# An eight-core graph network kernel: the turning of set one's normalised features goes ahead of the last state's, and five spare products go

## The chip, the cores and the metric

The kernel runs on the eight cores of one Trainium2 chip. Each core takes 16 of the 128 graphs and runs the same program on them; nothing passes between cores. The time is that of the slowest core, in microseconds on the device: 233.15 us before the change, the median of 3 runs (232.85 to 233.47).

## The reference, cut to what matters

Four layers stand one behind another, each a residual on `x` with `h = relu(layernorm(x))` as its input. The change lies where the first ends and the second begins.

```
# layer 0: gated graph layer, three steps per set of graphs
for i in range(3):
    aggr = A^T @ (h @ weight[i])
    r, z = sigmoid(...), sigmoid(...)          # of aggr and h
    n = tanh(i_n + r * h_n)
    h = (1 - z) * n + z * h
x = x + h
# layer 1: additive attention
h  = relu(layernorm(x))
Wh = h @ W
e  = (Wh @ a1)[:, :, None] + (Wh @ a2)[:, None, :]
x  = x + elu(softmax(where(adj > 0, e, -9e15)) @ Wh)
# layer 2: the same with a leaky relu and a softmax over the other axis; layer 3: a transformer block
```

## The kernel before

**Tiling.** A core's 16 graphs are four sets (`SETS` = 4) of four graphs (`G` = 4). A set is a tile of 128 partitions by 512 columns, a graph 128 of its columns. Everything on even sets uses buffer 0 and on odd sets buffer 1 (`s = m % 2`), and so do the PSUM banks. `x_sb` holds the residual of all sets, nodes on the partitions; states and features lie turned, features on the partitions. "Turning" is four TensorE products of 128x128 against an identity, one for each graph.

**Stages.** The recurrent layer runs its 12 steps in the order of `ORDER`: two turns, three steps, two streams. The last step is number 11, of set 3. Then come eight additive slots: slots 0 to 3 are the first additive layer on sets 0 to 3, slots 4 to 7 the second. "Set one" in the first additive layer is norm number `SETS + 1` = 5.

**Order.** Every engine has its program written out by hand in `write_engines`, and an engine works strictly in that order. Semaphores tie the engines together. Around the change the orders are these.

- TensorE: `g.run()` ends with `candidate(11)` (line 397 into `bankB`). Then `a.score(0)` (lines 770 and 776, `bankC`), `a.make_wh(0)` (line 798, `bankE` and `bankG`), `g.stay_awake(SETS - 1, 5)` (line 237: five bf16 products of 128x512 into `bankD`, read by nobody), `g.to_nodes(SETS - 1)` (line 392: the last state into `bankB`), `g.to_features(SETS + 1)` (line 166: the z of set one into `bankD`). Then slot 1: `make_wh(1)` (`bankF`, `bankH`), `score(1)` (`bankD`), `turn_probs(0)` (line 810), `weigh(0)` (line 823, `bankA`), `turn_h(2)` (line 166, the z of set two into `bankC`).
- ScalarE: the tanh of step 11 (line 576), the table load for the exponential (line 853), `take_wh(0)` (line 864), `take_h(1)` (line 857, `hT` from `bankD`), `exponentials(0)` (line 886), `take_wh(1)`, `take_probs(0)` (line 893), `take_h(2)`.
- VectorE: after the gates of step 11 the `normalise` of set one (line 157), `gru_kept` (line 671), `gru_state` (line 677), `take_top(0)` (line 972), `row_bias(0)` (lines 980 and 982), `result(2)` and `result(3)` (line 614: the turned states into `x_sb`), then for set two the statistics (lines 122, 128, 132), `take_top(1)`, `normalise` (line 157).
- GpSimd: the product z times h of step 11 (line 703), then the inverse root of each set's variance (line 146, `norm_rstd`), which `normalise` waits for.

`to_features(5)` waits for the gate r of step 11 (`r_ready`, since `bankD` is its source) and for `norm.z_ready`. `to_nodes(3)` waits for `state_ready`. `stay_awake(3, 5)` waits for the same `r_ready`. `make_wh(1)` waits for `hT_ready`.

Of the kernel before, what the change touches and what calls it, by code (L numbers as in the profile page):

```python
# [13 lines left out]
SETS = GRAPHS // G  # L14
# [1898 lines left out]
def write_engines(nc, w, x_sb, adj, wt, gru, att, proj, attn, ffn):  # L1913
# [6 lines left out]
    with nc.Block() as block:  # L1920
        @block.sync
        def _(sp):
            gru.load(sp)
            rotations, results = attn.sync(sp, proj), ffn.sync(sp)
            for m in range(SETS):
                rotations.turn(m)
            for e in ffn.STORED:
                results.store(e)
            results.finish()
# [26 lines left out]
        @block.tensor  # L1956
        def _(pe):
            g, a, p, t, f = gru.tensor(pe), att.tensor(pe), proj.tensor(pe), attn.tensor(pe, proj), ffn.tensor(pe)
            g.run()
            pe.wait_ge(wt.scores_ready, 1)  # L1960
            a.score(0)
            a.make_wh(0)
            g.stay_awake(SETS - 1, 5)
            g.to_nodes(SETS - 1)
            g.to_features(SETS + 1)
            for slot in range(1, 2 * SETS):
                a.slot(slot, a.turn_h if slot < 2 * SETS - 1 else lambda _: p.turn_h(0))
            for slot in range(SETS - 2):
                p.queries(slot)
                p.keys(slot)  # L1970
                if slot == 0:
                    a.stay_awake(2 * SETS - 1)
                p.turn_h(slot + 1)
                if slot == 0:
                    a.weigh(2 * SETS - 1)
                p.values(slot)
                p.mask(slot)

            p.queries(SETS - 2)
            p.keys(SETS - 2)  # L1980
            p.values(SETS - 2)
            p.turn_h(SETS - 1)
            t.queries(0)
            p.mask(SETS - 2)
            p.queries(SETS - 1)
            p.keys(SETS - 1)
            t.queries(2)
            p.values(SETS - 1)
            t.queries(4)
            t.queries(6)  # L1990
            t.queries(8)
            p.mask(SETS - 1)
            t.turn_top(0)
            for n in range(ALL_UNITS + 1):
                if n % 2 == 0:
                    if n == 0:
                        t.first_scores()
                    elif n < ALL_UNITS:
                        t.scores(n, n + AHEAD)
                    if n > 0:  # L2000
                        t.weigh(n - 2)
                        t.weigh(n - 1)
                    if n >= 6 and n % 4 == 2:
                        t.turn_back((n - 6) // 4, range(2) if n <= LAST_SPLIT else range(PAIRS))
                    elif 6 < n <= LAST_SPLIT + 2:
                        t.turn_back((n - 8) // 4, range(2, PAIRS))
                if n == 20:
                    f.turn_ctx(0)
                if n == 22:
                    f.project_ctx(0)  # L2010
                    f.turn_ctx(1)
                if n == 24:
                    f.project_ctx(1)
                if n == 26:
                    f.turn_y(0)
                if n == 28:
                    f.turn_ctx(2)
                if n == 30:
                    f.project_ctx(2)
                    f.turn_y(1)  # L2020
            f.slot(0, meanwhile=lambda: t.turn_back(ALL_UNITS // 4 - 1))
            f.turn_ctx(SETS - 1)
            f.slot(1, meanwhile=lambda: f.project_ctx(SETS - 1))
            for slot in range(2, SETS):
                f.slot(slot)
# [118 lines left out]
```

## Time and profile before

| | before |
|---|---|
| median of 3 runs | 233.15 us (232.85 to 233.47) |
| the profiled execution, its own time | 233.5 us |
| its slowest core (core 2), first to last instruction | 231.7 us |
| the other seven cores | 230.0 to 231.0 us |
| TensorE busy | 205.1 us, 89% |
| VectorE busy | 186.6 us, 81% |
| ScalarE busy | 146.2 us, 63% |
| GpSimd busy | 72.9 us, 31% |

The profile is of one execution and of its slowest core. Its span stands 1.8 us below the execution's own time; the rest is the start and the end around the first and the last instruction. Times in rows are microseconds from the start of the span. A matmul's end is modelled: two that follow each other overlap in the records, so the distance between starts tells what one takes. A shape such as 128x512 is partitions by elements.

### The profile page before, as it was taken

What the parts mean: (1) busy time and instruction counts of PE and PEld (TensorE: products, weight loads), DVE (VectorE), ACT (ScalarE), POOL (GpSimd) and SP (SyncE); (2) the same over time, 40 slices, a digit from 0 to 9 for tenths busy, and PEclk for the clock granted to TensorE, in tenths of its full rate; (3) what the DMA queues carried; (4) which work ended last, traced back from release to release, by engine and by line L of the source; (5) the groups of instructions that cost most, each with busy time, mean ns of one, the idle gap of its engine ahead of it and who ended that gap; (6) DMA issues with size and microseconds to landing.
All of it is one profiled execution on the core that took longest, in us unless ns stands there. A gap on an engine that the chain in (4) does not pass through costs nothing.

```text
span 231.7 us, 5839 instructions; the slowest of 8 cores (230.0 to 231.7 us)
## 1 busy us (share of the span) xinstructions
PE 205.1 (89%) x2261; PEld 130.7 (56%) x2267; DVE 186.6 (81%) x561; ACT 146.2 (63%) x315; POOL 72.9 (31%) x72
## 2 busy tenths in 40 slices
PE   7898999989989887779899999979898999999960
PEld 3343544544445465558775666655555767876760
DVE  3879899898889895887988997866665689778883
ACT  4356458675665575888888777398445556556650
POOL 5213432542672703012221110199600120130262
PEclk9999999999999999999999999999999999999997
DMA  6980000000000000000000033120000000000112
GB/s 135 320 253 8 3 0 0 3 1 0 0 3 1 0 0 0 3 0 0 6 0 1 14 81 90 33 65 3 3 6 3 4 3 0 3 1 0 48 59 77
DMA packets 4395, 7.13 MB, mean 31 GB/s; under 512 B 656, under 2 KB 2576, under 8 KB 4240
## 3 DMA queue, kind: packets, MB, share of 16 engines
q1 hardware_dynamic: 4368, 6.76, 9.8%
q8 instruction: 18, 0.29, 0.6%
q14 instruction: 9, 0.07, 0.1%
HBM read 4.14 MB, written 1.05 MB: 22 GB/s over the span
## 4 chain that ended last, share of the span: by engine, by line
PE 52%; DVE 28%; ACT 8%; issue 7%; POOL 3%; DVEq 1%; POOLq 0%
PE bankG L1655 3%; PE bankA L232 3%; DVE norm_z L157 3%; DVE gru_state L677 3%; PE bankF L1418 3%; PE bankH L1655 2%; DVE norm_stats L122 2%; DVE gru_kept L671 2%; DVE h L157 2%; PE bankH L1429 2%; DVE attn_top L1463 2%; DVE gru_split L596 2%; PE bankA L1303 2%; DVE gru_split L594 2%; DVE x_sb L1010 1%
## 5 line engine op out<-in xcount | busy, mean ns | idle before, releaser
L146 POOL TENSOR_TENSOR norm_rstd<-norm_vareps,minus_half 128x4 f32<-128x4 f32 x16 | 16.3, 1020 | 50.1 <-DVE norm_vareps L132 50.1
L703 POOL TENSOR_TENSOR gru_zh<-gru_z,gru_state 128x512 f32<-128x512 f32 x8 | 10.2, 1269 | 21.9 <-ACT gru_z L567 21.9
L157 DVE TENSOR_SCALAR norm_z<-x_sb,norm_mv,norm_rstd 128x128 f32<-128x128 f32 x48 | 14.8, 372 | 0.5 <-POOL norm_rstd L146 0.5
L122 DVE BATCH_NORM_STATS2 norm_stats<-x_sb 128x6 f32<-128x128 f32 x64 | 13.9, 279 | 1.3 <-DMA x_sb<-in_x 1.0
L146 POOL TENSOR_TENSOR ffn_norm_rstd<-ffn_norm_vareps,minus_half 128x4 f32<-128x4 f32 x4 | 4.1, 1024 | 30.7 <-DVE ffn_norm_vareps L132 30.7
L1575 POOL TENSOR_TENSOR ffn_rstd<-ffn_vareps,minus_half 128x4 f32<-128x4 f32 (+1 forms) x5 | 4.9, 980 | 19.1 <-DVE ffn_vareps L1780 19.0
L1655 PE MATMUL bankG<-pack,ffn_hidden 128*128 128x128 f32 x80 | 10.0, 280 | 0.5 <-ACT ffn_hidden L1688 0.5
L562 ACT ACTIVATE gru_r<-bankD,b_rz 128x512 f32<-128x512 f32 x6 | 4.1, 687 | 9.9 <-PE bankD L397 9.9
L1655 PEld LDWEIGHTS bankG<-pack,ffn_hidden 128*128 128x128 f32 x80 | 9.6, 191 | 1.2 <-DVE ffn_y L1760 0.9
L1463 DVE TENSOR_REDUCE attn_top<-bankB 128x4 f32<-128x512 f32 x10 | 6.8, 684 | 4.1 <-PE bankG L1303 4.1
L1418 PE MATMUL bankF<-attn_probs,v 128*17 128x128 f32 x256 | 10.1, 276 | 0.0
L1110 POOL TENSOR_SCALAR h<-h 128x512 f32<-128x512 f32 x4 | 6.0, 1489 | 13.1 <-DVE attn_shift L1479 13.1
L1448 ACT ACTIVATE attn_probs<-bankE 128x512 f32<-128x512 f32 x10 | 6.0, 595 | 6.1 <-PE bankC L1310 5.6
L1448 ACT ACTIVATE attn_probs<-bankD 128x512 f32<-128x512 f32 x11 | 6.5, 595 | 4.7 <-PE bankE L1310 4.7
L1463 DVE TENSOR_REDUCE attn_top<-bankA 128x4 f32<-128x512 f32 x10 | 6.9, 685 | 3.1 <-PE bankB L1303 3.1
L1448 ACT ACTIVATE attn_probs<-bankC 128x512 f32<-128x512 f32 x11 | 6.6, 597 | 4.3 <-PE bankD L1310 3.0
L703 POOL TENSOR_TENSOR gru_zh<-gru_z,gru_first 128x512 f32<-128x512 f32 x4 | 5.1, 1270 | 13.2 <-ACT gru_z L567 13.2
L1303 PE MATMUL bankA<-k,q 32*128 32x128 f16 x120 | 8.7, 215 | 0.5 <-issue 0.5
L1310 PE MATMUL bankD<-q,k 32*128 32x256 f16 x66 | 9.2, 268 | 0.0
L677 DVE TENSOR_TENSOR gru_state<-gru_zh,gru_kept 128x512 f32<-128x512 f32 x12 | 9.0, 750 | 0.1
L1310 PE MATMUL bankC<-q,k 32*128 32x256 f16 x66 | 9.0, 268 | 0.0
L1303 PE MATMUL bankB<-k,q 32*128 32x128 f16 x120 | 8.7, 215 | 0.0
(399 smaller groups left out, 763.5 us busy)
## 6 DMA issues: line engine op xcount, KB each, us to landing
pack<-in_pack SPq DMA_DIRECT2D x1, 1030.5 KB, 10.0
x_sb<-in_x SPq DMA_DIRECT2D x4, 256.0 KB, 8.2
adj<-in_adj SPq DMA_DIRECT2D x4, 256.0 KB, 8.9
attn_turned<-barred SPq DMA_DIRECT2D x8, 96.0 KB, 2.2
out<-ffn_xo SPq DMA_DIRECT2D x3, 256.0 KB, 2.0
attn_turned<-barred SPq DMA_DIRECT2D x8, 64.0 KB, 2.7
wt_gru_pack<-in_gru_pack SPq DMA_DIRECT2D x1, 384.0 KB, 6.1
row_pack<-in_row_pack SPq DMA_DIRECT2D x1, 384.0 KB, 11.6
```

Of the source, the lines that this page charges most:

```text
L122: nc.vector.bn_stats(norm.stats[i % 2][:, g, :], x[:, graph(g)])
L146: nc.gpsimd.tensor_tensor(norm.rstd[s][:], norm.vareps[s][:], w["minus_half"][:], ALU.pow).then_inc(norm.rstd_ready, 1)
L157: nc.vector.tensor_scalar(z[:, graph(g)], x[:, graph(g)], norm.mv[s][:, g, 0:1], norm.rstd[s][:, g:g + 1], ALU.subtract, ALU.mult).then_in ...
L232: nc.tensor.matmul(fold_b[0][:], w["ident"][:], w["ident"][:].unsqueeze(1).broadcast_to([P, G, P]), start=True, stop=True)
L677: nc.vector.tensor_tensor(state[s][:], zh[s][:], kept[s][:], ALU.subtract).then_inc(state_ready, 1)
L703: nc.gpsimd.tensor_tensor(zh[s][:], z[s][:], h_of(k, s)[:], ALU.mult).then_inc(zh_ready, 1)
L1303: return nc.tensor.matmul(bank[:, out], q[m][rows, a, 2 * half + g, par], k[m][rows, b, graph(2 * half + g)], start=False, stop=last)
L1310: return nc.tensor.matmul(out.rearrange("p (r n) -> p r n", r=2), k[m][rows, b, graph(2 * half + g)], q[m][rows, a, 2 * half + g], start=F ...
L1418: inst = nc.tensor.matmul(o_b[32 * j:32 * j + HD + 1, graph(pair)], v[:, m * G + 2 * half + g, 2 * pair + par, :], probs[n % RING][:, grap ...
L1448: nc.scalar.activation(probs[n % RING][:], s2_b[n % RING][:], ACT.Exp).then_inc(probs_ready, 1)
L1463: nc.vector.reduce_max(top[m][:, pair, 4 * half:4 * half + 4], by_graph(query_bank(n)[:]), AX.X).then_inc(top_ready, 1)
L1655: inst = nc.tensor.matmul(out_bank(f, g)[:, graph(g)], hidden[s][:, b, graph(g)], w["Wff2_T"][:, b, :], start=first and b == 0 and g == gr ...
```

## The change

TensorE's program loses `g.stay_awake(SETS - 1, 5)`, and `g.to_features(SETS + 1)` stands ahead of `g.to_nodes(SETS - 1)`. The other engines' programs are the same.

```diff
             pe.wait_ge(wt.scores_ready, 1)
             a.score(0)
             a.make_wh(0)
-            g.stay_awake(SETS - 1, 5)
+            g.to_features(SETS + 1)
             g.to_nodes(SETS - 1)
-            g.to_features(SETS + 1)
             for slot in range(1, 2 * SETS):
                 a.slot(slot, a.turn_h if slot < 2 * SETS - 1 else lambda _: p.turn_h(0))
```

## Rows read from the trace of the kernel before

**Rows 1.** Page, section 2: granted TensorE clock in 40 slices, tenths of full speed.
```profile
PEclk9999999999999999999999999999999999999997
```

**Rows 2.** Chain that ended last, 82 to 91 us: start, us, what.
```profile
82.62 1.08 PE bankD L237 x5
83.70 0.44 PE bankB L392 x4
84.14 0.45 PE bankD L166 x4
...
84.61 0.61 ACT hT L857
...
85.35 0.69 PE bankF L798 x4
...
88.68 1.16 PE bankA L823 x8
89.84 0.45 PE bankC L166 x4
```

**Rows 3.** Timeline, ScalarE: start, us, engine, line, operation, out<-in, count, [idle before <- releaser].
```profile
83.05 0.38 ACT L864 ACTIVATE att_Wh<-bankG 128x260 f32<-128x260 f32 x1
...
84.61 0.60 ACT L857 ACTIVATE hT<-bankD 128x512 f32<-128x512 f32 x1 [1.19 <-PE bankD L166]
...
85.10 0.36 ACT L886 ACTIVATE att_probs<-bankC,att_bias 128x128 f32<-128x128 f32 x1
...
90.31 0.60 ACT L857 ACTIVATE hT<-bankC 128x512 f32<-128x512 f32 x1 [1.69 <-PE bankC L166]
```

**Rows 4.** Timeline, VectorE and GpSimd, 79 to 94 us.
```profile
79.68 2.08 DVE L157 TENSOR_SCALAR norm_z<-x_sb,norm_mv,norm_rstd 128x128 f32<-128x128 f32 x4
...
82.46 0.69 DVE L677 TENSOR_TENSOR gru_state<-gru_zh,gru_kept 128x512 f32<-128x512 f32 x1
...
83.99 0.16 DVE L982 TENSOR_TENSOR att_bias<-att_Wh,att_low 128x4 f32<-128x4 f32 x1
...
84.67 0.68 DVE L614 SCALAR_TENSOR_TENSOR x_sb<-bankB,x_sb 128x512 f32<-128x512 f32 x1
...
86.62 0.17 DVE L132 TENSOR_SCALAR norm_vareps<-norm_mv 128x4 f32<-128x4 f32 x1
...
86.94 1.03 POOL L146 TENSOR_TENSOR norm_rstd<-norm_vareps,minus_half 128x4 f32<-128x4 f32 x1 [6.02 <-DVE norm_vareps L132]
...
87.59 0.69 DVE L972 TENSOR_REDUCE att_top<-bankD 128x4 f32<-128x512 f32 x1 [0.80 <-PE bankD L776]
...
88.20 1.11 DVE L157 TENSOR_SCALAR norm_z<-x_sb,norm_mv,norm_rstd 128x128 f32<-128x128 f32 x4
...
93.30 0.69 DVE L972 TENSOR_REDUCE att_top<-bankC 128x4 f32<-128x512 f32 x1 [2.22 <-remote]
```

**Rows 5.** Timeline, later slots: a normalise that waited for its root, and a hidden one.
```profile
98.59 1.01 POOL L146 TENSOR_TENSOR norm_rstd<-norm_vareps,minus_half 128x4 f32<-128x4 f32 x1 [6.36 <-DVE norm_vareps L132]
...
99.00 0.69 DVE L972 TENSOR_REDUCE att_top<-bankD 128x4 f32<-128x512 f32 x1 [0.55 <-PE bankD L776]
...
114.97 1.01 POOL L146 TENSOR_TENSOR norm_rstd<-norm_vareps,minus_half 128x4 f32<-128x4 f32 x1 [4.33 <-DVE norm_vareps L132]
116.08 1.12 DVE L157 TENSOR_SCALAR norm_z<-x_sb,norm_mv,norm_rstd 128x128 f32<-128x128 f32 x4 [0.47 <-POOL norm_rstd L146]
...
117.62 0.60 ACT L857 ACTIVATE hT<-bankD 128x512 f32<-128x512 f32 x1 [0.43 <-PE bankD L166]
```

**Rows 6.** Windows: length, busy PE, PEld, DVE, ACT, POOL, then clock and DMA.
```profile
85.35:88.01 2.66, 2.64 (x15) 1.76 (x15) 1.74 (x10) 1.83 (x10) 1.03 (x1) 1.00 0.00 0
88.01:91.06 3.05, 1.60 (x13) 1.39 (x13) 2.91 (x17) 1.34 (x4) 0.00 (x0) 1.00 0.00 0
```

**Rows 7.** Windows of core 2 behind its last matmul.
```profile
224.00:225.00 1.00, 0.08 (x1) 0.00 (x0) 0.79 (x4) 0.00 (x0) 1.00 (x2) 1.00 0.00 0
...
228.00:229.00 1.00, 0.00 (x0) 0.00 (x0) 0.21 (x1) 0.00 (x0) 0.00 (x0) 0.80 0.25 94
```

## The prediction

> **What bounds the kernel now.** I read four views: the page for the clock, then the chain that ended last for the stretch of the change, then the timeline of each engine there, and last the windows. The clock row [rows 1] shows TensorE at its full 2.4 GHz level in every slice but the last. The change is on TensorE, and the question is whether TensorE's order sets the time there. The chain says yes: from 82.62 us it runs through the five spare products (1.08 us), the last state's turning (0.44), the turning of set one's z (0.45), and then through ScalarE's `hT` at 84.61 and back to TensorE's `make_wh(1)` at 85.35 [rows 2]. ScalarE confirms it from its side: before that `hT` it stood idle for 1.19 us, and what released it was `bankD` of line 166 [rows 3]. So set one's features come late because of what stands ahead of their turning, and both the spare products and the state's turning do.
>
> But a second chain runs beside this one, and the view of the chain doesn't show it because it ended earlier. VectorE works without a gap from the long normalise at 79.68 through `gru_state` (82.46), the bias (83.99), both results (the second at 84.67) to `norm_vareps` at 86.62; GpSimd takes the inverse root from 86.94 to 87.97; and only then can set two be normalised, at 88.20 before the change [rows 4]. Nothing in that chain waits for what the change moves. I use it as the bound below.
>
> **The change part by part.** All sums are made on core 2 of the profiled execution, whose own time is 233.5 us with a span of 231.7; that is 0.35 us above the median of 233.15, and I take the difference over to the median.
>
> *The five products.* They stand on the chain with 1.08 us [rows 2]. Their removal frees TensorE at 82.62. Nobody reads `bankD` after them; nothing is added, and no DMA is involved.
>
> *The turning of z moved ahead.* Its two waits are over by then: the four pieces of z are written by 79.68 + 2.08 = 81.76 [rows 4], 0.86 us before TensorE is free, and the gate r was read earlier still, since the products removed waited for the same semaphore. It takes 0.45 us on the chain [rows 2], so `bankD` is ready at about 82.62 + 0.45 = 83.07 plus some 0.15 for the modelled end. ScalarE is then the later one: its last copy of Wh starts at 83.05 and takes 0.38 us [rows 3], so `hT` can start at 83.33 to 83.43. I take 83.4, against 84.61: **1.2 us earlier**. The bounds of this piece alone are 1.19, the idle time in the row, and 1.28.
>
> *The state's turning moved behind.* It waits for `gru_state`, which ends at 82.46 + 0.69 = 83.15 [rows 4]. It would then run to about 83.15 + 0.1 + 0.5 = 83.8. Queued behind it on TensorE is `make_wh(1)`, and that can't start before `hT` has ended, about 83.4 + 0.6 = 84.0. So the state's turning is hidden under ScalarE's `hT`, with about 0.2 us to spare; without that cover it would cost at most its own 0.44. The one who waits for it is VectorE's second result, which starts at 84.67 because the first is ahead of it [rows 4]; it gains nothing and loses nothing.
>
> *What the 1.2 us then meet.* `make_wh(1)`, `score(1)` and the turning of the first probabilities follow on TensorE, all 1.2 earlier: their stretch starts at 84.15 where it was 85.35. ScalarE's exponentials have their bias at 83.99 + 0.16 = 84.15, so they start at about 84.2 where they started at 85.10 [rows 3, 4]: 0.9 earlier, and that is enough, since they were not what the turning of the probabilities waited for. `weigh(0)` starts at 88.68 - 1.2 = 87.5 and TensorE is free for set two's z at 89.84 - 1.2 = 88.65 [rows 2].
>
> Here the VectorE chain comes in. The root is ready at 87.97 as before [rows 4]. `take_top(1)`, which started at 87.59 after waiting 0.80 us for `score(1)`, now starts right behind `norm_vareps`, at about 86.7, and is over before the root comes. In a later slot, where the normalise too waited for its root, it started 116.08 - (114.97 + 1.01) = 0.10 us after it, and `hT` followed the start of the normalise by 117.62 - 116.08 = 1.54 us [rows 5]. So set two is normalised from about 88.07 and its `hT` starts at 89.61, against 90.31 before [rows 3]: **0.70 us earlier**, not 1.2. Half a microsecond of the gain is left in TensorE's and ScalarE's new wait for set two's z. What is late next is thus the inverse root on GpSimd, with VectorE's results and statistics behind it.
>
> *What of it lasts.* In the next slot VectorE stood idle for 2.22 us before the top at 93.30 [rows 4], and its root runs hidden, so its own chain doesn't bind again while TensorE and ScalarE come 0.7 us earlier. All loads have long landed, and from there to the end every engine works on what this chain delivers: the 0.7 us should be carried through to the last store. Sum: 233.5 - 0.7 = 232.8 for the profiled execution, and **233.15 - 0.7 = 232.45 us** for the median, that is -0.30%. Bounds of the sum: 0.13 us, if only the start of the normalise counted (88.20 - 88.07), and 1.28, if the second chain didn't bind.
>
> *A rule that speaks against it.* TensorE is still doing something in the place of the products: two turnings, some 1.1 us, and then it waits for `hT` from 83.8 to 84.15. In the trace the windows behind the change are as loose as that or looser, at the full clock: from 88.01 to 91.06 TensorE was busy for 1.60 of 3.05 us, and the granted clock is 1.00 [rows 6]. The Trainium skill ("TensorE: Matmul & The Clock Gate", Part 4, PE-mode transpose) says that a transpose doesn't count as TensorE being busy in the same way as a product, for the gate that gives the full clock. By that rule the five products would be the only thing that counts between `make_wh(0)` and `make_wh(1)`, and the time would come out as in the rival on the clock below. The same window of the row holds the turning of set two, waits and `weigh(0)` alone, and stayed at 1.00; so I follow the row.
>
> **The rivals.**
>
> *The gain is given back: same.* Its mechanism: `take_top(1)` now runs on VectorE under the whole inverse root on GpSimd, and the two get in each other's way. That such things happen is in the rows: the normalise at 79.68 took 2.08 us for four pieces where the one at 88.20 took 1.11 [rows 4], so 0.97 us is the price of a clash. The top would then end at 86.7 + 0.69 + 0.97 = 88.36, the normalise start at about 88.3, later than before, and `hT` at 88.3 + 1.54 = 89.84, which leaves 0.47 us; with the root prolonged as well nothing is left. It gives 232.7 to 233.15. Against it: at 98.59 a root of 1.01 us ran beside a top of 0.69 us, and both had their usual length [rows 5]. The same result comes from any wait further down that holds half of the gain.
>
> *The change doesn't do what it says on the second chain: more than forecast.* If VectorE's chain starts earlier than I think, because something in it did wait for TensorE, the whole 1.2 us arrives: 231.95. Against it is that no row of it from 79.68 to 86.62 shows an idle time; for it only that rows are merged.
>
> *The clock falls: slower.* One mechanism, in one place: without the products TensorE has turnings and waits from 82.6 to 84.15, and again a stretch from about 88.65 to 90.35 with little but one turning, where waiting used to be 0.5 us shorter. If the gate falls to its level of 1.2 GHz there, the chain's products take twice the time: `make_wh`, `score` and the turning were 2.64 us of busy time in the window from 85.35 to 88.01 [rows 6], so one slot at half clock costs 2.6, less the 0.7 won: 233.15 - 0.7 + 2.6 = 235.05 us. It decides from 0.7 us of such loss, that is from about a quarter of a slot. For it: the products kept TensorE busy for 1.08 us in just this stretch [rows 2]. Against it: after its last product at 224 TensorE kept the full clock past 228 [rows 7], with nothing to do at all, and the loosest stretch here is far shorter than that.
>
> **How the numbers follow.** Forecast 0.60; given back 0.21; more than forecast 0.08; clock falls 0.11. The predicted time is the forecast's, 232.45. The range takes in the forecast with the spread of the runs before (0.3 us each side), the case that is given back up to 233.15 and a little over, and the larger gain down to 231.9: 231.85 to 233.3, which leaves out the clock and some edges. A measurement of this kernel can tell about 0.3%, or 0.7 us, from no change, and the forecast lies right on that line: of its 0.60 I give 0.35 to faster and 0.25 to same. With the larger gain that makes 0.43 for faster, 0.46 for within 0.3%, and 0.11 for slower.
>
> **What would show it.** In the profile after: line 237 is gone; `hT` from `bankD` follows the copies of Wh with hardly any idle time, some 1.2 us earlier relative to `gru_state`; `make_wh(1)` waits for `hT`, not for the state's turning; `take_top(1)` stands ahead of the root's end; the normalise of set two now waits for the root; the `hT` of set two starts 7.15 us after the start of `gru_state` (89.61 - 82.46) where it was 7.85. From there on all distances are as before, and the last stores come 0.7 us earlier. The forecast is wrong if the root starts earlier relative to `gru_state` (then more is won), if a granted clock below 1.00 shows between 82 and 100 us on any core, or if one of the later slots is longer than its counterpart.

## The result and the profile after

The changed kernel took 231.91 us, the median of 6 runs (231.86 to 232.58), beside 232.9 us for the kernel before in 6 runs (232.75 to 233.47). The ratio is 0.996 with a 95% interval of 0.9944 to 0.9976. The forecast was 232.45 us, or -0.30%; the kernel is faster by about 1.0 us, or 0.4%. The profiled execution took 232.58 us, its slowest core (core 5) 230.8, the other cores 229.1 to 230.3. In some executions of either kernel the cores of one die show a lower granted clock and the time is up to a tenth longer; the ratios here leave them out, the medians don't.

The chain of the profile after, in the stretch of the change (start, us, what):

```profile
81.85 1.28 ACT L853
...
83.35 0.55 ACT att_Wh L864 x2
83.90 0.50 ACT hT L857
...
84.53 0.68 PE bankF L798 x4
...
87.86 1.16 PE bankA L823 x8
...
89.03 1.02 PE bankC L166 x4
...
90.08 0.61 ACT hT L857
```

The five products, the state's turning and the turning of set one's z have all left the chain [rows 2]; in their place stand ScalarE's table load and its two copies of Wh. The second thing to see is the turning of set two's z at 89.03: four pieces took 0.45 us on the chain before and take 1.02 now, because they come one by one as VectorE writes them. The timeline says what they follow:

```profile
82.94 0.69 DVE L677 TENSOR_TENSOR gru_state<-gru_zh,gru_kept 128x512 f32<-128x512 f32 x1
...
83.68 0.66 PE L392 MATMUL bankB<-ident,gru_state 128*128 128x128 f32 x4
83.79 0.60 ACT L857 ACTIVATE hT<-bankD 128x512 f32<-128x512 f32 x1
...
84.53 0.68 PE L798 MATMUL bankF<-pack,hT 128*128 128x130 f32 x4 [0.19 <-ACT hT L857]
...
87.09 0.17 DVE L132 TENSOR_SCALAR norm_vareps<-norm_mv 128x4 f32<-128x4 f32 x1
87.17 0.68 DVE L972 TENSOR_REDUCE att_top<-bankD 128x4 f32<-128x512 f32 x1
...
87.41 1.03 POOL L146 TENSOR_TENSOR norm_rstd<-norm_vareps,minus_half 128x4 f32<-128x4 f32 x1 [6.02 <-DVE norm_vareps L132]
...
88.54 1.11 DVE L157 TENSOR_SCALAR norm_z<-x_sb,norm_mv,norm_rstd 128x128 f32<-128x128 f32 x4 [0.69 <-POOL norm_rstd L146]
...
90.08 0.60 ACT L857 ACTIVATE hT<-bankC 128x512 f32<-128x512 f32 x1 [2.27 <-PE bankC L166]
```

ScalarE no longer waits before the first `hT`; its 1.19 us of idle time [rows 3] are gone there and stand, in part, before the second one: 2.27 us where it was 1.69. The root on GpSimd is where it was, 4.47 us after the start of `gru_state` (87.41 - 82.94; before 86.94 - 82.46 = 4.48 [rows 4]), and VectorE now waits for it.

Since cores and executions start a little apart, I count from the start of the last `gru_state`: the first `hT` before is at 84.61 - 82.46 = 2.15. The first three landmarks below are equal on all eight cores of each profile to 0.02 us.

| start after the last gru_state, us | before | after | difference |
|---|---|---|---|
| `hT` of set one | 2.15 | 0.85 | -1.30 |
| `hT` of set two | 7.85 | 7.14 | -0.71 |
| `hT` of set three | 13.55 | 12.84 | -0.71 |
| first `attn_probs` of layer 3, median of the cores | 67.94 | 67.24 | -0.70 |
| end of the span, median of the cores | 147.90 | 147.01 | -0.89 |

### The profile page after: what moved, and what is told of

It is laid out like the page before. It is cut to its first block, busy times and chain, and to the rows that moved or that the text cites. A ratio compares the mean times of both kernels' runs of the same rounds, so it can differ in the third digit from the quotient of the medians.

```text
span 230.8 us, 5835 instructions; the slowest of 8 cores (229.1 to 230.8 us)
## 1 busy us (share of the span) xinstructions
PE 205.7 (89%) x2262; PEld 130.5 (57%) x2262; DVE 186.6 (81%) x561; ACT 146.3 (63%) x315; POOL 73.0 (32%) x72
## 3 DMA queue, kind: packets, MB, share of 16 engines
HBM read 4.14 MB, written 1.05 MB: 22 GB/s over the span
## 4 chain that ended last, share of the span: by engine, by line
PE 51%; DVE 28%; ACT 9%; issue 7%; POOL 3%; DVEq 1%; POOLq 0%
PE bankG L1655 3%; PE bankA L232 3%; DVE norm_z L157 3%; PE bankF L1418 3%; DVE gru_state L677 3%; PE bankH L1655 2%; DVE gru_kept L671 2%; DVE norm_stats L122 2%; PE bankH L1429 2%; DVE h L157 2%; DVE gru_split L596 2%; DVE gru_split L594 2%; DVE x_sb L1010 1%; ACT att_new L901 1%; PE bankD L397 1%
## 5 line engine op out<-in xcount | busy, mean ns | idle before, releaser
L232 PE MATMUL bankA<-ident 128*128 128x512 f32 x10 | 7.6, 936 | 1.6 <-POOL ident L199 1.6
```

Of the source, the lines that this page charges most:

```text
L232: nc.tensor.matmul(fold_b[0][:], w["ident"][:], w["ident"][:].unsqueeze(1).broadcast_to([P, G, P]), start=True, stop=True)
```

## The experiments

Two theories stand against each other. By the **two-chain theory** of the prediction, TensorE's order and VectorE's order both lead to `hT` of set two, the later one decides, and the change moved the first until the second took over. The rivals are that one chain alone decides, and that the spare products act through the clock.

**1. Only take the five products out.**

```diff
             a.make_wh(0)
-            g.stay_awake(SETS - 1, 5)
             g.to_nodes(SETS - 1)
             g.to_features(SETS + 1)
```

> The five products are taken out and the order is left: the last state is turned first, then the z of set one. Distances are counted from the start of the last gru_state. Two-chain theory: the state's turning can't start before the state is there (0.74 after its start), the z follows at about 1.2, and hT of set one starts at 1.83 where before it was 2.15; hT of set two follows at 7.53 (before 7.85), because TensorE's chain is still the later one (VectorE's chain alone would allow 7.14). Gain 0.32 us, ratio to before 0.9986. Rival 'the products are the whole of it': they cost 1.08 us on the chain, so the gain is 0.7 or more and the order change is worth nothing (ratio 0.997 or less). Rival 'clock': a granted clock under 1.00 between 82 and 100 us on some core, and a ratio over 1.003.

Ratio 0.999 (0.9961 to 1.0019), which by itself tells nothing from no change. The timeline does:

```profile
83.94 0.69 DVE L677 TENSOR_TENSOR gru_state<-gru_zh,gru_kept 128x512 f32<-128x512 f32 x1
...
85.82 0.60 ACT L857 ACTIVATE hT<-bankD 128x512 f32<-128x512 f32 x1 [0.91 <-PE bankD L166]
...
91.52 0.60 ACT L857 ACTIVATE hT<-bankC 128x512 f32<-128x512 f32 x1 [1.69 <-PE bankC L166]
```

The distances are 1.88 and 7.58 us, expected 1.83 and 7.53. Taking out the products' 1.08 us on the chain is worth only 0.27: behind them stands the wait for the state, which was hidden under them.

**2. Only change the order.**

```diff
             g.stay_awake(SETS - 1, 5)
-            g.to_nodes(SETS - 1)
             g.to_features(SETS + 1)
+            g.to_nodes(SETS - 1)
```

> The five products stay and stand ahead of the z of set one, which goes ahead of the last state's turning. Two-chain theory: hT of set one starts 0.44 us earlier, 1.71 after the start of the last gru_state where it was 2.15; the state's turning is hidden under that hT; hT of set two at 7.41 (before 7.85). Gain 0.44 us, ratio 0.9981. Together with the run that only removes the products (0.32) that is 0.76, where both together gave 0.71 at hT of set two: nearly a sum, but only because 7.14 is the floor that VectorE's chain sets. Rival 'the order is worth nothing': ratio 1.000 and hT of set two at 7.85.

Ratio 0.9988 (0.9968 to 1.0008).

```profile
83.43 0.69 DVE L677 TENSOR_TENSOR gru_state<-gru_zh,gru_kept 128x512 f32<-128x512 f32 x1
...
84.95 0.60 PE L392 MATMUL bankB<-ident,gru_state 128*128 128x128 f32 x4
85.15 0.60 ACT L857 ACTIVATE hT<-bankD 128x512 f32<-128x512 f32 x1 [0.75 <-PE bankD L166]
...
90.86 0.60 ACT L857 ACTIVATE hT<-bankC 128x512 f32<-128x512 f32 x1 [1.69 <-PE bankC L166]
```

1.72 and 7.43 us in this core, as expected to 0.02: the order is worth 0.44 us, and the state's turning at 84.95 runs beside `hT`. At `hT` of set one the two edits alone give 0.27 + 0.44 = 0.71, and together they give 1.30. They help each other there: without the products the wait for the state lies open ahead of z, and only the new order takes z out from behind it. That the sum of the two runs for set two, 0.71, is what both bring together is chance, for there the other chain cuts off the rest. The next two runs show this.

**3. The changed kernel, with five products back where TensorE has time.**

```diff
         def stay_awake(m, times):
-            pe.wait_ge(r_ready, last_step(m))
-            wt.stay_awake(r_b[m % 2], times)
+            pe.wait_ge(z_ready, last_step(m))
+            wt.stay_awake(z_b[m % 2], times)
...
             g.to_features(SETS + 1)
+            g.stay_awake(SETS - 1, 5)
             g.to_nodes(SETS - 1)
```

They now write `bankF`, since `bankD` holds the turned z.

> The changed kernel with the five products put back, into another bank, between the turning of z and the turning of the last state. Two-chain theory: hT of set one starts at 0.85 after the start of the last gru_state, as in the changed kernel; the state's turning ends some 0.8 us later, and make_wh(1) starts about 0.4 us later than in the changed kernel (at about 2.0 where it was 1.59); but TensorE has 0.5 us to spare until set two is normalised, so hT of set two stays at 7.14 to 7.2, and the time is that of the changed kernel within 0.1 us: ratio to before 0.996 to 0.997. Rival 'TensorE's chain alone decides': 0.4 us slower than the changed kernel, hT of set two at 7.55. Rival 'the products matter through the clock': faster than the changed kernel by more than 0.3 us.

Ratio 0.997 (0.9944 to 0.9997).

```profile
82.90 0.69 DVE L677 TENSOR_TENSOR gru_state<-gru_zh,gru_kept 128x512 f32<-128x512 f32 x1
83.33 1.24 PE L237 MATMUL bankF<-identb 128*128 128x512 bf16 x5
83.75 0.60 ACT L857 ACTIVATE hT<-bankD 128x512 f32<-128x512 f32 x1
84.41 0.60 PE L392 MATMUL bankB<-ident,gru_state 128*128 128x128 f32 x4
84.84 0.61 PE L798 MATMUL bankF<-pack,hT 128*128 128x130 f32 x4
...
90.04 0.60 ACT L857 ACTIVATE hT<-bankC 128x512 f32<-128x512 f32 x1 [1.99 <-PE bankC L166]
```

`make_wh(1)` starts 1.94 us after `gru_state` instead of 1.59, and `hT` of set two is at 7.14 all the same. So TensorE has at least 0.35 us to spare in the changed kernel, and the same five products that were on the path cost nothing at any landmark up to layer 3 (its first `attn_probs` is at 67.22, in the changed kernel at 67.24). Nor do they bring anything: the granted clock is 1.00 in this stretch with and without them.

**4. Shorten the second chain in the changed kernel.** VectorE takes the last state's result (0.60 us) behind set two's moments.

```diff
                     moments(nc, dve, norm, following, x_of(following))
+                if between:
+                    between()
                 if taken(a):
                     take_top(a)
...
             g.result(SETS - 2)
-            g.result(SETS - 1)
             for slot in range(1, 2 * SETS):
-                a.slot(slot)
+                a.slot(slot, between=(lambda: g.result(SETS - 1)) if slot == 1 else None)
```

> The changed kernel, and VectorE takes the last state's result into x (0.60 us) behind the moments of set two instead of ahead of them. Two-chain theory: the moments and the inverse root come 0.60 us earlier, set two is normalised from about 4.95 after the start of the last gru_state (changed kernel 5.61), and now TensorE is the later one again with weigh(0): hT of set two at about 6.55, where it is 7.14 in the changed kernel and 7.85 before. Gain 0.6 us against the changed kernel, 1.3 against before: ratio to before 0.9935 to 0.9945. Rival 'VectorE's chain doesn't bind': hT of set two stays at 7.14 and the ratio at 0.996 to 0.997.

Ratio 0.992 (0.9884 to 0.9957).

```profile
82.98 0.69 DVE L677 TENSOR_TENSOR gru_state<-gru_zh,gru_kept 128x512 f32<-128x512 f32 x1
...
84.59 0.68 DVE L614 SCALAR_TENSOR_TENSOR x_sb<-bankA,x_sb 128x512 f32<-128x512 f32 x1
...
85.30 0.87 DVE L122 BATCH_NORM_STATS2 norm_stats<-x_sb 128x6 f32<-128x128 f32 x4
...
86.67 0.17 DVE L132 TENSOR_SCALAR norm_vareps<-norm_mv 128x4 f32<-128x4 f32 x1
86.75 0.68 DVE L614 SCALAR_TENSOR_TENSOR x_sb<-bankB,x_sb 128x512 f32<-128x512 f32 x1
86.98 1.03 POOL L146 TENSOR_TENSOR norm_rstd<-norm_vareps,minus_half 128x4 f32<-128x4 f32 x1 [5.55 <-DVE norm_vareps L132]
...
88.12 1.11 DVE L157 TENSOR_SCALAR norm_z<-x_sb,norm_mv,norm_rstd 128x128 f32<-128x128 f32 x4
...
89.65 0.60 ACT L857 ACTIVATE hT<-bankC 128x512 f32<-128x512 f32 x1 [1.80 <-PE bankC L166]
```

`hT` of set two is at 6.67 us on all cores, 0.47 earlier than in the changed kernel; expected were 6.55 and 0.6. The second chain did bind. My 0.6 was too much by 0.12, because the statistics now start 0.71 us after the result they read (85.30 - 84.59) and not 0.60 as behind an unrelated one (85.74 - 85.14 in the changed kernel): the wait for its own result shows. I had also expected TensorE to be the later one again, and it isn't: the normalise starts at 5.14 and `hT` follows it by 1.53 us, as in the changed kernel (7.14 - 5.61). VectorE's chain still decides, by an estimated 0.12 us (6.67 less the 6.55 that TensorE's chain would allow).

**5. The same edit in the kernel before.**

> The kernel before, with VectorE taking the last state's result behind the moments of set two, as in the run on the changed kernel that won 0.47 us at hT of set two. Two-chain theory: before the change TensorE's chain is the later one, so hT of set two stays at 7.85 us after the start of the last gru_state although its root is ready 0.46 us earlier; ratio 1.000 (within 0.1 us). Rival 'VectorE's order is worth its 0.47 us by itself': hT of set two at 7.4 and ratio 0.998.

Ratio 1.001 (0.998 to 1.0039), `hT` of set two at 7.85 on all cores, though the root starts at 4.00 where it was 4.47.

```profile
83.97 0.69 DVE L677 TENSOR_TENSOR gru_state<-gru_zh,gru_kept 128x512 f32<-128x512 f32 x1
...
91.83 0.60 ACT L857 ACTIVATE hT<-bankC 128x512 f32<-128x512 f32 x1 [1.68 <-PE bankC L166]
```

So the same 0.47 us is worth nothing as long as TensorE's chain is the later one, and all of itself once it isn't. With runs 1 to 4 this shows the two-chain theory from both sides.

**6. Ten products instead of five, in the kernel before.** The edit is `g.stay_awake(SETS - 1, 10)`.

> The kernel before with ten spare products in place of five. Two-chain theory: each product is 0.215 us on TensorE's chain, which is the later one: hT of set one at 3.23 (2.15 + 1.08), hT of set two at 8.93 (7.85 + 1.08), ratio 1.0046. Rival 'the products lie in a wait': nothing moves. Rival 'the products help through the clock': less than 1 us is lost at the end though hT of set two is 1.08 later.

Ratio 1.0055 (1.0039 to 1.007); `hT` of set one at 3.23, of set two at 8.93, both to the hundredth as expected. Each further product on the path costs its 0.215 us and gives nothing back.

```profile
83.37 0.69 DVE L677 TENSOR_TENSOR gru_state<-gru_zh,gru_kept 128x512 f32<-128x512 f32 x1
...
86.16 0.69 DVE L614 SCALAR_TENSOR_TENSOR x_sb<-bankB,x_sb 128x512 f32<-128x512 f32 x1 [0.50 <-PE bankB L392]
...
92.30 0.60 ACT L857 ACTIVATE hT<-bankC 128x512 f32<-128x512 f32 x1 [1.69 <-PE bankC L166]
```

The middle row is VectorE's second result. It now waits for the last state's turning, and the root starts at 5.07 where it was 4.47. So the two chains aren't independent: VectorE's also hangs on TensorE's, with some slack.

**7. What such products can do for the clock.** The changed kernel without the eight other ones, ahead of the turning for the second projection:

```diff
                 p.keys(slot)
-                if slot == 0:
-                    a.stay_awake(2 * SETS - 1)
                 p.turn_h(slot + 1)
```

> The changed kernel without the eight other spare products (line 787, 1.7 us on TensorE ahead of the turning for the second projection). It asks what such products do for the clock: TensorE is then idle for some 2 us there, longer than anywhere in the stretch of the change. Theory 'off the path, and the clock holds': VectorE is the bound there (the normalise waits for its root), so the time is that of the changed kernel within 0.1 us, and the granted clock is 1.00 around 127 us on all cores. Rival 'the clock falls there': a granted clock of 0.5 on some cores between 125 and 140 us and a time 1 to 3 us longer.

My theory missed here. The ratio to before is 0.9999 (0.9984 to 1.0013), so the gain of the change is lost again, and the granted clock fell on six of eight cores. Core 0, windows of a microsecond (length, busy PE, PEld, DVE, ACT, POOL, clock, DMA):

```profile
124.00:125.00 1.00, 0.97 (x3) 0.14 (x1) 0.87 (x9) 0.95 (x5) 0.00 (x0) 1.00 0.00 0
125.00:126.00 1.00, 0.00 (x0) 0.00 (x0) 0.67 (x1) 1.00 (x4) 0.65 (x1) 1.00 0.02 8
126.00:127.00 1.00, 0.10 (x1) 0.13 (x1) 0.60 (x3) 1.00 (x3) 0.37 (x1) 1.00 0.00 0
127.00:128.00 1.00, 1.00 (x5) 0.71 (x6) 1.00 (x4) 0.28 (x1) 0.00 (x0) 0.77 0.00 0
128.00:129.00 1.00, 1.00 (x7) 1.00 (x6) 0.96 (x5) 0.60 (x1) 0.00 (x0) 0.50 0.00 0
...
131.00:132.00 1.00, 0.95 (x9) 0.75 (x9) 1.00 (x3) 0.63 (x2) 0.00 (x0) 1.00 0.00 0
```

TensorE had been idle for 1.93 us, had just begun to turn, and then worked at the 1.2 GHz level from 127.5 to 131.0. What this fall costs is read from the timeline of the same core:

```profile
126.90 1.15 PE L166 MATMUL bankD<-ident,h 128*128 128x128 f32 x4 [1.93 <-DVE h L157]
127.84 1.92 PE L823 MATMUL bankB<-att_Wh,att_probs 128*128 128x128 f32 x8
129.55 1.73 PE L1156 MATMUL bankG<-pack,hT 128*128 128x128 f32 x8
```

`weigh(7)` takes 1.92 us where it takes 1.06 at the full clock, and layer 3's first `attn_probs` comes 0.81 us later than in the changed kernel, as the median of the cores. On the two cores whose clock stayed it comes at 67.25, as in the changed kernel: the products weren't on the path, and that half of the theory held.

But the clock isn't the whole of the loss. From the first `attn_probs` to the end of the span all eight cores take 80.31 to 80.93 us, with a median of 80.57 where the changed kernel's was 79.75 in its profile, and the two cores that never left the full clock are among the longest (80.93 and 80.84). All eight have a gap at the same product of TensorE, in which it waited for nothing that the profile shows. On core 4, one of the two, it is this one; the product ahead of it starts at 166.21:

```profile
167.49 0.39 PE L1296 MATMUL bankG<-attn_turned,minus_ident 32*32 32x512 bf16 x1 [0.90 <-issue]
```

The distance is 1.28 us on the cores 4 and 7 and 0.73 or 1.01 on the others. Why TensorE stops there no run shows.

**8. Turnings in the place of the eight products.**

```diff
-            for _ in range(AWAKE):
-                nc.tensor.matmul(turn_b[a % 2][:], w["identb"][:], columns_of(barred, 0), start=True, stop=True)
+            for n in range(2 * AWAKE):
+                nc.tensor.transpose(turn_b[a % 2][:, graph(n % G)], w["L1_W_T"], w["ident"][:])
```

> The changed kernel with the eight spare products of line 787 replaced by sixteen turnings of a 128x128 fp32 tile against the identity, which take TensorE as long (16 times 0.11 us is 1.76 us, the eight products took 1.7). Without the eight products the granted clock fell at 127.5 to 128.1 us on six of eight cores, and the time was 1.2 us longer than that of the changed kernel. If a turning keeps the clock as a product does (what I took from the rows when I forecast), the clock stays at 1.00 around 127 us on all cores and the time is that of the changed kernel, ratio 0.994 to 0.997. If a turning doesn't count, as the Trainium skill says (TensorE: Matmul & The Clock Gate, Part 4, PE-mode transpose), the clock falls near 127.5 us on about as many cores as without the products, and the ratio is 0.999 to 1.002.

Ratio 0.9961 (0.9935 to 0.9987), and the clock is 1.00 on all eight cores in the windows from 124 to 131 us. Core 0, the same stretch (columns as above):

```profile
124.00:127.00 3.00, 2.80 (x20) 2.06 (x18) 2.11 (x12) 2.96 (x10) 1.02 (x1) 1.00 0.01 3
127.00:128.00 1.00, 1.00 (x6) 0.71 (x7) 1.00 (x4) 0.32 (x2) 0.00 (x0) 1.00 0.00 0
128.00:131.00 3.00, 2.95 (x23) 2.42 (x23) 2.86 (x13) 2.34 (x4) 1.01 (x1) 1.00 0.00 0
```

Sixteen fp32 turnings, 1.9 us of TensorE, held the clock where idle time had let it fall on six of eight, in one profiled execution each. The Trainium skill's rule in "TensorE: Matmul & The Clock Gate" (Part 4) that a transpose doesn't count as busy for the clock in the same way isn't what these fp32 turnings by an identity show; the measurement decides. Whether turnings alone would also raise the clock from its lower level, no run here shows. What the change left between `make_wh(0)` and `make_wh(1)` are such turnings, too.

**9. The changed kernel again, and the better version beside it.**

> The changed kernel once more, beside the other runs of this group. Two-chain theory: the distances from the start of the last gru_state to hT of set one, two and three are those measured already on all cores, 0.85, 7.14 and 12.84 us (before 2.15, 7.85, 13.55), and the gain is the 0.71 us of hT of set two: ratio 0.997. The first measurement had 0.996 and a profiled execution in which the attention stage too was 0.2 us shorter. If that 0.2 us belongs to the change, the ratio is 0.996 again and the same stage is shorter again; if it is the stage's own spread, the ratio is nearer to 0.997.

> The changed kernel a third time, as the neighbour of the other two of this group: hT of set two at 7.14, ratio 0.997 by the 0.71 us that hT of set two gained, 0.994 to 0.996 if the two measurements so far (0.996, 0.9941) show more than spread.

> The changed kernel with the last state's result behind the moments of set two, a second time, in one group with the changed kernel. Two-chain theory: hT of set two at 6.67 us after the start of the last gru_state on all cores (changed kernel 7.14), 0.47 us less at the end, ratio to before 0.002 lower than that of the changed kernel beside it. Rival: the 0.47 us are taken back later, and the two ratios are the same.

The changed kernel had 0.9941 (0.9924 to 0.9959) and 0.9954 (0.9926 to 0.9982), with `hT` of set two at 7.14 both times on all cores. The late result had 0.9915 (0.9885 to 0.9946) with 6.67, in one group with 0.9954: 231.65 us beside 232.37 and 233.56. It has its 0.47 us still at layer 3's first `attn_probs` (66.77 beside 67.26), and its median is the lowest of the three kernels. The intervals of the two ratios overlap, so against the changed kernel the landmarks are the firmer evidence.

## Why the prediction was right, and where it missed

*The free stretch.* Forecast: `hT` of set one 1.2 us earlier, bounds 1.19 to 1.28. Measured: 1.30. The step that was mis-sized is when ScalarE gets to it. I let it wait for the end of the last copy of Wh, 83.33 to 83.43; the two follow each other 0.27 us after the start (83.52 and 83.79), as the copies themselves do. It cost nothing in the end.

*The hidden turning.* Right: the state's turning starts 0.74 us after `gru_state` and ends under `hT`, and `make_wh(1)` waits for `hT`, for 0.19 us. Run 3 shows that its cover was larger than my 0.2 us, since `make_wh(1)` can start another 0.35 us later without moving `hT` of set two.

*The second chain.* Right, and it is what kept the forecast from 1.2: the normalise 0.13 us earlier (5.61 for 5.74 after `gru_state`), `hT` of set two at 7.14 where I had 7.15, runs 3, 4 and 5 as its proof. One sentence went too far: that nothing in this chain waits for what the change moves. Its second result reads the state's turning, which the change moved. Here that came early enough; run 6 shows the wait (0.50 us) when it doesn't.

*What lasts.* 0.71 us at `hT` of set three and 0.70 at the start of layer 3's attention: carried through as forecast. But the median fell by 1.0 us, and by 1.1 and 1.2 in the later groups; the three ratios are 0.996, 0.9941 and 0.9954, where the forecast was 0.997, which two of the three intervals include. This is the step that missed by size: I let all distances behind the change stay as before. It is more than the spread of one slowest core. The span of the median core, averaged over the executions that the ratio counts, is 1.03 and 1.04 us shorter in the later groups (229.79 for 230.82, 229.74 for 230.78). In run 3, where the chain is that of the change and five products more stand in TensorE's program, it is 0.64 us shorter (230.10 for 230.74), with a ratio of 0.997, as I had forecast for the change.

So the further 0.3 to 0.4 us aren't in the two chains, whose landmarks run 3 shares with the changed kernel. They lie in part behind `attn_probs`, where the median of the cores was 79.95 us to the end of the span before, 80.08 in run 3, and 79.75, 79.85 and 79.88 in the three profiles of the changed kernel; in others it was 79.83 to 80.30, and 80.57 in run 7. The stage differs from core to core too, by 79.56 to 81.33 us before and 79.59 to 80.63 after. One source of this spread can be seen in the slowest core before:

```profile
174.78 0.39 PE L1296 MATMUL bankE<-attn_turned,minus_ident 32*32 32x512 bf16 x1
175.95 0.39 PE L1296 MATMUL bankC<-attn_turned,minus_ident 32*32 32x512 bf16 x1 [0.79 <-issue]
```

Two products of one row of 16 stand 1.17 us apart, and TensorE waited for nothing that the profile shows. No other core of that execution has a gap at this place, but five of them, and this one, have one at 162 to 163 us, of 0.54 to 1.09 us between starts. The changed kernel has such gaps too. Its slowest core has a long one close to the place of the first, 1.05 us between starts, and its third profile has one there on three cores:

```profile
175.43 0.22 PE L1319 MATMUL bankE<-attn_shift,select 32*128 32x128 f16 x1 [0.84 <-issue]
```

So a long gap on one core isn't peculiar to the kernel before. The gaps keep their places as long as TensorE's program keeps its length (before and runs 2, 3 and 5), and stand elsewhere or have other lengths when it is shorter (the changed kernel, run 7). That the further gain comes from where they fall is an explanation which fits these numbers; no run shows it, and the cause of that part stays open.

*The rivals.* The clash of the top with the root didn't come: 0.68 and 1.03 us side by side, both as usual. The larger gain didn't come by its mechanism, for the root starts 4.47 us after `gru_state` in both kernels. Its number, 231.95, is nearer to the measured 231.91 than my 232.45, and 231.91 lies only 0.06 us inside my range. A quarter of a microsecond of that is the kernel before, which has 232.9 in six runs where I started from 233.15 in three; the rest is the further gain that I hadn't forecast. That the range holds the time is in part luck. The clock held on all cores in every run of the change, as I gave it; but the ground I gave was weak. I argued from the end of the kernel, where TensorE stood idle from 224 us and fell past 228 [rows 7], that a stretch this short is safe. That was one core, and a late one. On core 5 of the same profile the clock fell at 224.6, 2.3 us behind the last product, which ended at 222.3 (columns as in rows 7):

```profile
224.00:225.00 1.00, 0.00 (x0) 0.00 (x0) 1.00 (x2) 0.00 (x0) 0.92 (x1) 0.82 0.30 103
```

Run 7 let the clock fall after an idle time of 1.93 us and part of a turning. The stretch behind the change has no idle time over 0.8 us, as the slots behind it, and they had kept the clock before as well; this comparison, which I had too, is the better ground.

## What to carry to other kernels

Where an edit shortens the chain that ended last, look for the one that ended second and write its slack down: here it turned 1.30 us into 0.71, and it named the next edit, which brought 0.47 more. Products that only keep TensorE awake can cost up to their full time on the path: five more cost 1.08 us, but taking out the five gave 0.27 until the wait beneath them was moved too. Off the path they cost nothing up to layer 3. So put them, or real work such as a turning, where the engine waits anyway, and check with the granted clock of every core whether that place needs them at all.

## What the runs showed of the hardware that I hadn't expected

The granted clock fell to its 1.2 GHz level on six of eight cores after TensorE had been idle for only 1.93 us between products and a turning, and stayed on the other two at the same place of the same program. The fall cost 0.81 us at the start of layer 3, as the median of the cores. Sixteen fp32 turnings against an identity kept the clock up as well as eight bf16 products did.

TensorE has gaps of 0.3 to 1.3 us between the starts of two products in the attention stage, in which it waits for nothing that the profile shows. They stand at the same few places on most cores of a kernel, their lengths differ by steps of some 0.27 us (0.73, 1.01 and 1.28 at one product in run 7), and they move when products are taken out of TensorE's program far ahead of them.
